# Order of work around the attention to feed-forward change, and who empties the attention banks

### What is the reference?

```
x = x + attn(layernorm(x), Wqkv, Wproj, bproj)
x = x + ffn(layernorm(x), w_gate, w_up, w_down)

# attn: per token, 16 heads of 64; the scores are between the heads of one token
qkv = einsum('bnm,fm->bnf', x, Wqkv); q, k, v = split(qkv)
scores = einsum('bnhd,bngd->bnhg', q, k) / 8.0
out = einsum('bnhg,bngd->bnhd', softmax(scores), v)
return einsum('bni,mi->bnm', out, Wproj) + bproj

# ffn: 1024 -> 4096 -> 1024, weights quantized to -1, 0, 1 times a scale, activations to 8 bits
h = silu(bitlinear(x, w_gate)) * bitlinear(x, w_up)
return bitlinear(h, w_down)
```

### What does the change do?

- Late in attention (from tile 6's output on) ScalarE copies both attention output banks, P[6] and P[7], to `attn_fm`; VectorE no longer copies P[7] there. The semaphore of the second copy is renamed from `v_AV` to `u_AV`, at all its waits.
- In the last tile GpSimd raises the second rows' variance to the power -0.5 at slot 14 instead of 15, and ScalarE rounds the second rows at slot 20 instead of 18.
- At the change-over VectorE does the last softmax maxima first, then the x sums, then the rest of the softmax; the statistics and quantization of rows 2 move from slot 22 behind them, between the first adds of unit 0. ScalarE empties four transposes of v before both exponentials, and rounds rows 2 later. SyncE loads weight column 4 ahead of the transpose of rows 2.
- In each fourth unit the x sums of the next pair stand behind the gate add instead of ahead of it.

The waits renamed in TensorE's body (four places) are left out below.

```
...
@@ -329,10 +329,10 @@
                             sync.wait_ge(SM[f"s_qo{p}"], 16 * stores_in_slot(p, NQ))
                         sync.wait_ge(SM["s_tq"], 32 * 16)
                         load_gu(3)
+                        sync.wait_ge(SM["t_S"], 2 * nt)
+                        load_gu(4)
                         xq_transpose(2)
                         load_xn(3)
-                        sync.wait_ge(SM["t_S"], 2 * nt)
-                        load_gu(4)
                     if it >= 1 and c in (12, 17):
                         for s in ((0, 1) if c == 12 else (2, 3)):
                             store_new(it - 1, s)
@@ -477,7 +477,7 @@
                         rstd(it + 1)
                     if it == nt - 1 and c == 5:
                         rstd_ffn(0)
-                    if it == nt - 1 and c == 15:
+                    if it == nt - 1 and c == 14:
                         rstd_ffn(1)
                     if it == nt - 1 and c == 23:
                         rstd_ffn(2)
@@ -802,8 +802,10 @@
                 sc.wait_ge(SM["t_AV"], 4 * a + 2 * half + pr + 1)
                 if a >= 1 and pr == 0:
                     sc.wait_ge(SM["t_pj"], 4 * (a - 1) + 2 * half + 2)
-                dst = attn_fm[half][:].rearrange("p (h bh pr w) -> p pr bh h w", h=16, pr=2, bh=2)[:, pr, 0, :, :]
-                sc.copy(dst, P[6][:].rearrange("p (h w) -> p h w", h=16)).then_inc(SM["a_AV"], 1)
+                dst = attn_fm[half][:].rearrange("p (h bh pr w) -> p pr bh h w", h=16, pr=2, bh=2)[:, pr, :, :, :]
+                sc.copy(dst[:, 0], P[6][:].rearrange("p (h w) -> p h w", h=16)).then_inc(SM["a_AV"], 1)
+                if a + 1 >= n1:
+                    sc.copy(dst[:, 1], P[7][:].rearrange("p (h w) -> p h w", h=16)).then_inc(SM["u_AV"], 1)
 
             def abs_sum(p):
                 sc.wait_ge(SM[f"s_stg{p % 2}"], 16 * (p // 2 + 1))
@@ -877,15 +879,14 @@
                             abs_sum(p)
                     if it == nt - 1 and c == 9:
                         x_round(0)
-                    if it == nt - 1 and c == 18:
+                    if it == nt - 1 and c == 20:
                         x_round(1)
             a = nt - 1
             for g in range(4):
                 vT_ev(a, g)
-                if g in (1, 3):
-                    expo(a, 1, g // 2)
+            expo(a, 1, 0)
+            expo(a, 1, 1)
             take_p1(0)
-            x_round(2)
             for g in range(4, 8):
                 vT_ev(a, g)
             av_ev(a, 0, 0)
@@ -893,6 +894,7 @@
             take_u2(0)
             take_p7(0)
             av_ev(a, 0, 1)
+            x_round(2)
             av_ev(a, 1, 1)
             silu_0(0)
             silu_1(0)
@@ -988,7 +990,7 @@
                 if a >= 1 and pr == 0:
                     v.wait_ge(SM["t_pj"], 4 * (a - 1) + 2 * half + 2)
                 dst = attn_fm[half][:].rearrange("p (h bh pr w) -> p pr bh h w", h=16, pr=2, bh=2)[:, pr, 1, :, :]
-                v.tensor_copy(dst, P[7][:].rearrange("p (h w) -> p h w", h=16)).then_inc(SM["v_AV"], 1)
+                v.tensor_copy(dst, P[7][:].rearrange("p (h w) -> p h w", h=16)).then_inc(SM["u_AV"], 1)
 
             def pj_ev(a, half, pc):
                 v.wait_ge(SM["t_pj"], 4 * a + 2 * half + pc + 1)
@@ -1186,7 +1188,7 @@
                         soft1(it - 1, 1, 1)
                     if it >= 1 and c in (2, 3):
                         soft2(it - 1, 1, c - 2)
-                    if it >= 1 and c in AVEV_SLOT:
+                    if 1 <= it < n1 and c in AVEV_SLOT:
                         av_ev(it - 1, *AVEV_SLOT[c])
                     if it + 1 < nt and c in STAT_SLOT:
                         stats(it + 1, STAT_SLOT[c])
@@ -1209,23 +1211,18 @@
                         ln_stats(1)
                     if it == nt - 1 and c == 17:
                         act_quant(1)
-                    if it == nt - 1 and c == 22:
-                        ln_stats(2)
-            x_sums(0)
-            act_quant(2)
             a = nt - 1
             soft1(a, 1, 0)
             soft1(a, 1, 1)
+            x_sums(0)
             soft2(a, 1, 0)
             soft2(a, 1, 1)
-            av_ev(a, 0, 0)
             up_1(0)
-            av_ev(a, 1, 0)
+            ln_stats(2)
             pj_ev(a, 0, 0)
-            av_ev(a, 0, 1)
+            act_quant(2)
             pj_ev(a, 0, 1)
             gate_0(0)
-            av_ev(a, 1, 1)
             up_0(0)
             pj_ev(a, 1, 0)
             h_mul(0, 0)
@@ -1255,9 +1252,9 @@
                 if u == 3:
                     if p >= 1:
                         add_out(j, 4)
-                    if p + 1 < npair:
-                        x_sums(p + 1)
                 gate_0(n)
+                if u == 3 and p + 1 < npair:
+                    x_sums(p + 1)
                 if u == 3 and p >= 1:
                     add_out(j, 5)
                     add_out(j, 6)
```

More of the change, by code:

```diff
@@ L135, in build_nc @@
             "g_zero", "v_st1", "g_rs1", "v_xn", "t_xnT", "a_xnT", "t_qkv", "a_qkv",
-            "t_S", "v_s1", "a_exp", "v_pT", "t_Vt", "a_Vt", "t_AV", "a_AV", "v_AV", "t_pj", "v_pe",
+            "t_S", "v_s1", "a_exp", "v_pT", "t_Vt", "a_Vt", "t_AV", "a_AV", "u_AV", "t_pj", "v_pe",
             "v_tq", "g_ts", "v_st2", "g_rs", "v_xm", "a_xf", "s_xT0", "s_xT1", "v_xs",
@@ L570, in scores @@
                         t.wait_ge(SM["a_AV"], 4 * it)
-                        t.wait_ge(SM["v_AV"], 4 * it)
+                        t.wait_ge(SM["u_AV"], 4 * it)
                     for half in range(2):
@@ L609, in av @@
                     t.wait_ge(SM["a_AV"], n)
-                    t.wait_ge(SM["v_AV"], n)
+                    t.wait_ge(SM["u_AV"], n)
                 for j in range(16):
@@ L631, in proj @@
                     t.wait_ge(SM["a_AV"], 4 * a + 2 * half + 2)
-                    t.wait_ge(SM["v_AV"], 4 * a + 2 * half + 2)
+                    t.wait_ge(SM["u_AV"], 4 * a + 2 * half + 2)
                 for h in range(16):
@@ L658, in product @@
                         t.wait_ge(SM["a_AV"], 4 * nt)
-                        t.wait_ge(SM["v_AV"], 4 * nt)
+                        t.wait_ge(SM["u_AV"], 4 * nt)
                     if n >= 1:
@@ L1211, in vector_body @@
                         act_quant(1)
[L1212 to L1215, removed]
             a = nt - 1
```

### What does the profiler show before the change?

How to read it: one execution, slowest core, us unless ns; L and a number is a source line. 1 busy time by engine, 2 the same in 40 slices (tenths; PEclk the granted TensorE clock), 3 DMA queues, 4 the chain that set the end, 5 groups by cost and what they waited for, 6 DMA issues and landing times.

```text
span 3674.8 us, 90444 instructions; the slowest of 8 cores (3658.0 to 3674.8 us)
## 1 busy us (share of the span) xinstructions
PE 3491.7 (95%) x34498; PEld 1949.5 (53%) x34498; DVE 2672.4 (73%) x3545; ACT 1509.4 (41%) x1922; POOL 1167.2 (32%) x1634
## 2 busy tenths in 40 slices
PE   6899999999899799999999999999999999999997
PEld 5677777777777544444444444444444444444442
DVE  2443348888878678788878887888788878787873
ACT  2555553333333243344334433443344334434441
POOL 1111112333333223343334333433343334333433
PEclk9999999999999899999999999999999999999998
DMA  9766765556665657778787877786878778877777
GB/s 196 194 191 202 207 195 170 178 180 197 200 203 173 206 162 175 178 178 186 175 171 182 186 175 172 186 188 175 180 183 190 172 181 183 180 175 180 184 170 176
DMA packets 504167, 674.14 MB, mean 183 GB/s; under 512 B 364160, under 2 KB 364416, under 8 KB 501888
## 3 DMA queue, kind: packets, MB, share of 16 engines
q0 software_dynamic: 108720, 366.04, 36.6%
q1 hardware_dynamic: 395024, 302.32, 35.0%
HBM read 501.49 MB, written 89.13 MB: 161 GB/s over the span
## 4 chain that ended last, share of the span: by engine, by line
PE 75%; DVE 7%; DMA 6%; DVEq 6%; issue 4%; ACT 1%; SPq 1%; POOL 0%; ACTq 0%; POOLq 0%
PE pp L688 39%; PE pp L711 18%; PE pp L557 10%; PE pp L636 5%; DMA xk<-xnb 2%; DVE q L1026 2%; DVEq L1025 2%; DMA x_ln<-x 1%; DMA stage<-wdT 1%; DMA stage<-wgT 1%; DVEq L938 1%; PE pp L539 1%; PE pp L616 1%; DVEq L966 1%; DVEq L983 1%
## 5 line engine op out<-in xcount | busy, mean ns | idle before, releaser
L688 PE MATMUL pp<-wgu,xk 128*128 128x512 fp8e4 x4096 | 949.7, 380 | 0.0
L489 POOL DMA_DIRECT2D ring<-wdn_scr x896 | 490.0, 547 | 1362.6 <-PE pp L711 1224.1
L711 PE MATMUL pp<-ring,dA 128*128 128x512 fp8e4 x3584 | 870.0, 382 | 21.9 <-DMA dA<-mh 15.4
L557 PE MATMUL pp<-xn_fm,wqkv_sb 128*64 128x256 bf16 x6144 | 753.1, 279 | 17.6 <-issue 11.4
L559 PE MATMUL pp<-xn_fm,wqkv_sb 128*64 128x256 bf16 x6144 | 753.8, 279 | 3.1 <-issue 3.1
L688 PE MATMUL pp<-wgu,xS 128*128 128x512 fp8e4 x3072 | 715.0, 379 | 17.5 <-DVE T L1102 17.5
L557 PEld LDWEIGHTS pp<-xn_fm,wqkv_sb 128*64 128x64 bf16 x6144 | 658.7, 112 | 72.8 <-issue 48.7
L559 PEld LDWEIGHTS pp<-xn_fm,wqkv_sb 128*64 128x64 bf16 x6144 | 658.7, 112 | 5.0 <-issue 4.9
L688 PEld LDWEIGHTS pp<-wgu,xk 128*128 128x128 f16 x4096 | 400.7, 98 | 485.6 <-issue 5.9
L711 PEld LDWEIGHTS pp<-ring,dA 128*128 128x128 f16 x3584 | 351.7, 98 | 454.2 <-issue 38.9
L688 PEld LDWEIGHTS pp<-wgu,xS 128*128 128x128 f16 x3072 | 298.6, 98 | 385.5 <-issue 33.9
(11 more groups left out here) (104 smaller groups left out, 3345.0 us busy)
## 6 DMA issues: line engine op xcount, KB each, us to landing
ring<-wdn_scr POOLq DMA_DIRECT2D x896, 256.0 KB, 4.3
x_ln<-x SPq DMA_DIRECT2D x64, 512.0 KB, 7.2
stage<-wuT POOLq DMA_DIRECT2D x64, 512.0 KB, 4.5
stage<-wgT POOLq DMA_DIRECT2D x64, 512.0 KB, 4.6
x_res<-x SPq DMA_DIRECT2D x64, 512.0 KB, 10.6
stage<-wdT POOLq DMA_DIRECT2D x64, 512.0 KB, 4.6
xnew_scr<-x_res SPq DMA_DIRECT2D x64, 512.0 KB, 5.8
xnb<-xnew_scr SPq DMA_DIRECT2D x64, 512.0 KB, 4.5
```

What stands on the lines that cost most here:

```text
L489: g.dma_start(out=ring[w % 6][:], in_=wdn_h[DN_OPERAND[h // 4], :, 4 * (h % 4):4 * (h % 4) + 4, :].rearrange("p m f -> p (m f)")).then_inc ...
L557: t.matmul(bank[0:64, hh * 256:(hh + 1) * 256], w, xf[:, m * 512:m * 512 + 256], start=(m == 0), stop=(m == 7))
L688: ins = t.matmul(bank[:, h * 512:(h + 1) * 512], row[:, m * 128:(m + 1) * 128], w[:, m * 512:(m + 1) * 512], start=(m == 0 and i in (0, 1, ...
L711: ins = t.matmul(P[4 + i % 2][:], rows[i][:, m * 128:(m + 1) * 128], ring[w % 6][:, (m % 4) * 512:(m % 4 + 1) * 512], start=(m == 0 and i ...
```

### How fast was the old version?

| | |
|---|---|
| median of 3 executions | 3691.28 us (3683.71 to 3699.14) |
| span of the profiled execution, slowest core | 3674.8 us |
| spans of the 8 cores | 3658.0 to 3674.8 us |
| TensorE busy | 3491.7 us (95%) |
| VectorE busy | 2672.4 us (73%) |
| ScalarE busy | 1509.4 us (41%) |
| GpSimd busy | 1167.2 us (32%) |
| mean granted TensorE clock, profiled core | 0.986 |
| chain that ended last | PE 75%, DVE 7%, DMA 6%, DVEq 6%, issue 4% |

### Faster or slower?

Change in run time: -1.1%.

Four executions of the changed kernel took 3640.0 to 3647.6 us, median 3642.01; the kernel before has a median of 3695.21 over four. The ratio is 0.9885, with a 95% interval of 0.9859 to 0.9911: about 42 us less on 3691. In some executions the cores of one die or of both ran at a lower clock; those executions are left out of all ratios, and those cores out of the mean times of a core at the end of the experiments.

A forecast was written before the change was run, and what follows sets the result against it. TensorE, busy 95% of the span, was taken to bound the kernel. Gains in late attention, the change-over and each fourth unit summed to 52 us, less 6 for reappearing waits, giving 3645 us, range 3626 to 3670.

The forecast's parts named there:

- 6 for waits that reappear: Whole kernel: 6 us taken off the 52 us sum for waits reappearing at stage loads, transposes and the next unit's sums.
- Late attention, 17 us forecast: Late attention: with both bank copies on ScalarE, 11.7 us of TensorE waits and about half of 10.3 us go.
- 14 us of waits: Change-over: of 16.6 us waits behind an exponential (12.0) and a rounding (4.6), 2 or 3 us stay; 14 us gained.
- 5 of clock: Change-over, 1230 to 1280 us: TensorE granted 0.77 of its clock; less standing gives back about 5 us, an estimate.
- Each fourth unit, 16 us forecast: Feed-forward fourth units: with the gate add before the x sums, nearly all of 17.5 us TensorE waits go; 16 us.
- The way to the other side: ScalarE holds up query-key-value evictions, deferred statistics the second pair's rows; all gains eaten, near 3700 us; no separate chance given.

### Why was the prediction right or wrong?

**The main cause.** TensorE stood still behind VectorE's and ScalarE's in-order lists, and the change shortened or reordered those lists: late attention lost 16.3 us (681.7 to 665.4, median of 8 cores), the change-over 13.7 us (68.8 to 55.1) and the feed-forward 5.0 us (2303.6 to 2298.6). Late attention is the stretch in which VectorE also quantizes the weights, the change-over the stretch from there to the first silu of the second rows, and the feed-forward the rest up to the last silu. Each of the three parts was also run alone against the kernel before and gave 16.1, 12.3 and 5.3 us in its own stretch and nothing clear of the 4 us scatter in the others. Together that is 35.0 us; the measured ratio of 0.9885 (0.9859 to 0.9911) is 42 us, with 33 to 52 us in its interval.

**The time and its sign.** I forecast 3645 us from a sum of 52 us less 6 for waits that reappear. It came to 3642.01 us. By stretches the forecast terms of 17, 19 and 16 us measured 16.3, 13.7 and 5.0 us: one was right in size, one somewhat and one far too large. That the time still came out within 3 us is partly luck: the 6 us taken off and the part of the gain that lies outside these stretches (42 us by the ratio beside 35.0) made up for most of the excess.

**Late attention, 17 us forecast, 16.3 measured: right size, wrong split.** The forecast said that the 11.7 us of waits on the attention output would go, and half of the 10.3 us on the residual adds. The first went to zero on all 8 cores; the second did not fall at all (median 10.7 before, 11.6 after). The reason I gave, that VectorE empties the bank late, is not the whole of it. With the banks emptied by ScalarE but VectorE's list filled up again with idle additions, no wait on the attention output was left, and yet the stretch took 696.0 us: TensorE stood 30.0 us at the residual add, and the mean time of a core was 8.4 us above that of the kernel before. With VectorE's bank copies left where they were and 32 passes of 0.68 us taken out of its statistics instead, the stretch took 662.5 us, though 10.2 us of waits on the attention output stayed; the waits on the residual adds fell to 1.5 us. So the load in VectorE's list (555.0 us busy in the stretch before, 530.7 after the full change, 537.6 with the shorter statistics) counts by itself, whoever releases the bank, and a wait removed without load removed came up at the next one. How the 16.3 us divide between the load and the prompt release is not shown. The idle additions were more load than the old copies (560.9 us busy in the stretch), as five of the 36 were stretched beside GpSimd to as much as 2.2 us. And the kernel with the shorter statistics ran on another chip, where the mean time of a core fell by only 9.9 us, with a standard error of 2.8, while moving the bank copies alone gave 19.7 us, with a standard error of 2.0, on the first chip. The gain did not follow the size of the load either: 24.3 us less busy gave 16.3 us, and 17.4 us less busy gave 19.2 us in the stretch. What the late stretch gained beyond the waits I cannot split further: TensorE's busy time there fell by 2.7 us (620.4 to 617.7), and 29 to 30 us of its idle time is charged to issue before and after alike.

**The change-over, 14 us of waits and 5 of clock forecast, 13.7 us in all measured: waits right, clock too large.** The evictions of v's transposes no longer stand behind exponentials whose scores VectorE has not reached; that wait fell from 12.2 to 2.2 us, and the wait on the v eviction from 3.5 to 0.7 us. With GpSimd's power and ScalarE's rounding put back to their old slots in the full change the latter came back (2.8 us) and the stretch grew by 2.7 us to 57.8 us, so the reordering of evictions and softmax is the larger share, 11.0 us. The clock did recover: on one same core the windows of the change-over before and after read

```profile
1233.90:1304.40 70.50, 53.01 (x960) 0.83 0.51 177
```

```profile
1222.40:1278.20 55.80, 52.48 (x980) 0.94 0.77 227
```

(length, TensorE busy, granted clock). But much of the slow clock before had lain over time in which TensorE waited anyway, where it costs nothing: of 17.1 us at the lower of the two levels, 1.2 GHz, in the change-over before (median of 8 cores) TensorE was busy in 9.1, and 3.4 us, nearly all of them busy, stayed at that level after. Its busy time fell by 1.6 us (52.6 to 51.0), not 5. The step that failed was to price a clock share of a window without asking how much work ran in it.

**Each fourth unit, 16 us forecast, 5.0 measured: the term that was mis-sized.** The mechanism is as forecast: with the x sums behind the gate add, VectorE's waits for the transposed rows fell from 173.7 to 11.8 us a core, as they now lie where VectorE would wait for TensorE. But the 17.5 us on which the term rested came from the slowest core, where the eight cores have a median of 11.9 us, and not all of it stood behind the x sums. Sorted by unit, it is 11.5 us in nine fourth units, 4.3 us in ten first units of the pair behind, and 1.8 us once, in the second unit of the feed-forward. Over the 8 cores the mean is 5.3 us in the fourth units, 3.5 us in the first ones, 1.8 us in that second unit and 1.4 us elsewhere. The step that failed was to read the whole row as waits behind the x sums. TensorE's timeline of the kernel before, on core 3, shows such a pair of waits, a fourth unit and the first unit behind it:

```profile
2227.86 1.89 PE L688 MATMUL pp<-wgu,xS 128*128 128x512 fp8e4 x8 [1.89 <-DVE T L1102]
...
2241.71 1.89 PE L688 MATMUL pp<-wgu,xS 128*128 128x512 fp8e4 x8 [0.31 <-DVE T L1102]
```

After, no core has a wait in a fourth unit any more, but 3.1 us a core stay in the first ones, 1.8 and 0.8 us in the others, with 1.2 us of new waits on ScalarE. VectorE's timeline of the kernel after, on its slowest core, shows one of those that stay:

```profile
2331.68 1.23 DVE L1104 TENSOR_TENSOR T<-pp,T 128x1024 f32<-128x1024 f32 x1 [4.34 <-PE pp L688]
2335.45 0.42 DVE L1087 TENSOR_TENSOR xS<-xk,xk 128x512 f16<-128x512 f16 x1 [2.54 <-DMA xk<-xnb]
...
2343.89 2.04 DVE L1129 SCALAR_TENSOR_TENSOR m<-T,agm,T 128x1024 f32<-128x1024 f32 x1 [0.26 <-issue]
...
2348.87 1.21 DVE L1099 TENSOR_TENSOR T<-pp,T 128x1024 f32<-128x1024 f32 x1
2350.00 1.22 DVE L1104 TENSOR_TENSOR T<-pp,T 128x1024 f32<-128x1024 f32 x1
```

and TensorE's timeline there:

```profile
2347.06 3.61 PE L688 MATMUL pp<-wgu,xk 128*128 128x512 fp8e4 x16 [0.81 <-ACT T L832]
2351.36 1.89 PE L688 MATMUL pp<-wgu,xS 128*128 128x512 fp8e4 x8 [0.69 <-DVE T L1104]
```

At 2331.68 the gate add of the fourth unit now runs on time. The rows still land late (the sums start at 2335.45 after 2.54 us of waiting), the products and maxima stand behind them, and the next unit's gate add at 2350.00 is the one TensorE waits for. Such waits are not new: the first units of a pair had them before as well.

**The way to the other side** was that ScalarE, with two copies in a row and a later rounding, holds up its own evictions. It did not show. ScalarE was busy 247.5 us beside 229.7 in late attention, and TensorE's waits for its evictions of the normalized rows did not grow (4.7 us before, 4.2 after).

**What stays open.** The whole times give more than the stretches. The ratio is 0.9922 for the order of the change-over alone (about 29 us, at least 18), with 12.3 us in its stretch, and 0.9957 for the x sums alone (about 16 us, at least 5.5), with 5.3 us. The mean time of a core fell by 19.7, 17.3 and 10.5 us with each part alone, beside 16.1, 12.3 and 5.3 us by stretch. The profiled execution of the kernel before had a core mean of 3664.3 us, and on the chip of those three kernels the same kernel had 3668.4 us over all executions; by an estimate from these two, some 4 us of each difference come from a short profiled execution. In which stretch the longer ones are longer was not seen, and each stretch rests on one execution. On the other chip the kernel before had a mean of 3655.6 us, and the full change with only GpSimd's power and ScalarE's rounding at their old slots gained 29.7 us a core, where the three parts alone add up to 47.5 us on the first chip. How much of that lies in the chip is not shown.

### What carries over to other kernels?

An engine that works through its list in order can show one limit at several waits. Here, removing the copy that others waited for gained at least in part by the load that it took off the list, and load taken off elsewhere gained too. So before moving an operation, ask where in that list the next waited-for operation stands. Behind a DMA wait, put first what is already ready and waited for. Price a wait by the median of the cores within the stretch, not by the slowest core's total; sort a row of waits by the place in the program before taking all of it for one cause; and price a lowered clock only by the work done under it.

### What did the runs show of the hardware?

A VectorE addition of two SBUF operands took 0.69 us by itself and 2.08 and 2.21 us where a 1.11 us GpSimd tensor_tensor began 0.4 and 0.55 us after its start; it ended about 0.55 us after GpSimd's both times, though it had started first. The copies out of PSUM that it replaced took no more than 0.69 us on any core in the kernel before, although the same GpSimd instructions began as long after their start. On core 3:

```profile
963.15 0.69 DVE L991 CAST attn_fm<-pp 128x512 bf16<-128x512 f32 x1 [0.23 <-issue]
```

```profile
963.56 1.11 POOL L412 TENSOR_TENSOR tqd<-q,tqd 128x512 fp8e4<-128x512 fp8e4 x1
```

The Trainium skill, page "SBUF — State Buffer", section "Who interferes with whom", says that a VectorE instruction with two SBUF inputs contends with a GpSimd instruction that reads SBUF, and one with at most one SBUF input outside the two-port modes does not; both halves agree with these rows.

Longer standing went with less clock in one kernel. With the idle additions TensorE did the same work of late attention in 627.8 us instead of 620.4 us, and its granted clock there was 0.963 (median of 8 cores), beside 0.980 before: standing 7.4 us longer behind VectorE (30.0 us, before 11.9 and 10.7) went with 7.4 us more of busy time, as more of it fell at the lower of the two levels, 1.2 GHz. It does not follow the sum of the waits: with only the bank copies moved, TensorE stood 11 us less behind VectorE than before, and its clock there was 0.979, its busy time 617.0 us.
